# Third layer's attention: values as the stationary operand in 32-column blocks, probabilities moving, the result turned back

## The chip, the cores and the metric

One Trainium2 chip runs the same program on its 8 cores (two dies of four), each core with 4 of the 32 batches. The metric is the device time of the slowest core in microseconds (us). The engines of a core are PE (TensorE), DVE (VectorE), ACT (ScalarE), POOL (GpSimd) and SP (SyncE, which issues DMAs). Each runs its own list of instructions in order, and semaphores hold them together.

## The reference, cut to what matters

Four layers follow each other on `x` of 32 x 128 x 128; each is a cross or self attention and a feed-forward part. The change is in the attention of the third layer (`L2_xattn`), 16 heads of 8 dimensions, 128 tokens. Per batch and head the logits are multiplied by the causal mask, passed through a 3x3 convolution over (query, key), masked again, and softmaxed:

```python
q, k, v = heads(x @ Wq), heads(x @ Wk), heads(x @ Wv)     # B, 16, 128, 8
attn = jnp.einsum('bhqd,bhkd->bhqk', q, k) * scale
attn = conv3x3_per_head(jnp.where(mask, 0.0, attn), kernels)
attn = jnp.where(mask, -jnp.inf, attn)
p = jax.nn.softmax(attn, axis=-1)
out = jnp.einsum('bhqk,bhkd->bhqd', p, v)                  # the product that the change is about
out = out.transpose(0, 2, 1, 3).reshape(B, T, D) @ proj_W + proj_b
```

## The kernel before, in words

The code is one function with a list for each engine; the order of the instructions on an engine is that of the code. All data is float32 here, and one float32 matmul or weight load shows as two records in the trace (a transpose as one).

In this stage a core handles its 4 batches one after the other. `s` (0 to 3) is the batch whose logits are being made, in `NCH` = 6 steps `t`; a step works on a chunk of three 128 x 128 maps, each map holding 16 rows of queries of 8 heads. Per chunk: `scores` on PE (two chunks at once, in every second step), `keep` on DVE (mask to zero), `convolve` on PE (three matmuls of 384 columns, one step later), `less_max` on DVE (three dependent instructions: mask, maximum, subtraction), `exponential` on ACT, `turn_maps` on PE (three transposes, three steps after the scores), `turned_out` on ACT, which copies them to `PT2`, the transposed probabilities of each head (keys x queries).

When all 6 chunks of a batch are in `PT2`, `attend` multiplies them with the values. `vaug` holds for each head 8 value columns and a column of ones, so that the ninth output column is the softmax's sum. `attend` is called for the batch before, `s - 1`, in quarters of four heads by the table `ATTEND`: one quarter in step 3, two in step 4, one in step 5. Each matmul has a head's `PT2` (128 x 128) stationary and 9 columns of `vaug` moving, and writes 9 columns of bank 7 with the queries on the partitions. At the start of step 0 of the next batch DVE's `normed` takes the reciprocal of the sums and multiplies (`o`); at the end of that step PE turns `o` (`outputs`), ACT copies it (`oT`), and in step 1 PE projects it (`project2`) and DVE updates `x` (`updated`). So batches 0 and 1 are finished within the loop, in the turns of batches 2 and 3. Batches 2 and 3 are finished behind the loop, in a tail written out by hand, where the first matmuls of the next part (`up2`), the keys and values of the fourth layer's context (`context_keys`, `context_values`) and the routing of the feed-forward part (`routing` on DVE) lie between them. In the tail ACT does `gate(0, 0)` (with a table load for Silu), `context_values`, `outputs`.

The first layer's attention (the function `attend(b, half)` further up in PE's list) already has another form: the values stationary in blocks of 32 columns (`vblk0`), the probabilities moving over 128 columns, results of four pairs of heads on partitions 0, 32, 64 and 96 of bank 6, a copy to `o9` and two transposes back. L1245 is the line in the helper `mm` through which every matmul goes, L1249 that in `turn`, L837 that in ACT's `copy`; in these helpers the shapes and tile names tell the operations apart.

Of the kernel before, what the change touches and what calls it, by code (L numbers as in the profile page):

```python
# [22 lines left out]
P = 128  # L23
# [7 lines left out]
NH = 16  # L31
# [118 lines left out]
def build(nc, A, out):  # L150
    with ExitStack() as ctx:
# [80 lines left out]
        vaug = sb("vaug", [P, 2, NH, HD + 1])  # L232
# [78 lines left out]
        def context_stage(n):  # L311
# [24 lines left out]
                         taps=2 * 5, s_ps=2 * NCH, keep=2 * NCH, conv_ps=2 * NCH, biased=2 * NCH, smax=2 * NCH,  # L336
# [15 lines left out]
        def carve_l0x(*shapes):  # L352
# [30 lines left out]
        A0, PT2, qM, qT2, kT2, negm, h1_1 = carve(  # L383
            (2, NBLK, KP), (2, NH, P), (2, GBLK, HG, RB), (2, P), (2, P), (GBLK, P), (4, 2 * P), end=FOLD_AT)
# [121 lines left out]
        def normed_dve(e, s, i, u, av, hd, dst):  # L506

            s.wait(e, "av_ps", i, u + 1)
            e.reciprocal(rden[:, u, :], av[:, :, hd]).then_inc(s["rden"], 1)
            s.wait(e, "rden", i, u + 1)  # L510
            e.tensor_tensor(dst, av[:, :, 0:hd], over(rden[:, u, :], 2, hd), ALU.mult).then_inc(s["o"], 1)

# [11 lines left out]
        def av_slot(u):  # L524
            return ps[:, 6 + u, 0:NH * (HD + 1)].rearrange("p (h d) -> p h d", h=NH)

        av7 = av_slot(1)
# [51 lines left out]
        ATTEND = {3: (0,), 4: (1, 2), 5: (3,)}  # L579
# [138 lines left out]
        def _(e):  # L718
# [21 lines left out]
            def keys_in(g, h):  # L740

                if g == 0:
                    e.wait_ge(s_const, 6)
# [91 lines left out]
        def _(e):  # L835
# [105 lines left out]
            e.wait_ge(s_const, 6)  # L941
# [240 lines left out]
            context_values()  # L1182
            outputs(STEPS - 1, 1)
# [59 lines left out]
        def _(e):  # L1243
# [520 lines left out]
            e.wait_ge(s_pad, 2)  # L1764
# [147 lines left out]
            context_keys(w3x)  # L1912
            l2f.wait(e, "route", 0, 2)
# [154 lines left out]
        def _(e):  # L2068
# [71 lines left out]
            e.wait_ge(s_const, 5)  # L2140
# [61 lines left out]
            back = ps[:, 6, 2 * P:4 * P].rearrange("q (p c) -> q p c", c=VROWS)[:, :, 0:2 * (HD + 1)].rearrange("q p (j d) -> q p j d", j=2)  # L2202

            def over_sums(b):
                l0x.wait(e, "ob_ps", b, 1)
                e.reciprocal(rden0[:, :, :], back[:, :, :, HD]).then_inc(l0x["rden"], 1)

            def normed(b):
                l0x.wait(e, "rden", b, 1)
                l0x.wait(e, "oT_ps", b - 1, 1)  # L2210
                e.tensor_tensor(o0.rearrange("q (p j d) -> q p j d", p=NPAIR, j=2), back[:, :, :, 0:HD], over(rden0[:, :, :], 3, HD), ALU.mult)\
# [343 lines left out]
            e.wait_ge(s_masks, 2)  # L2555
            def values(i, u):
                l2x.wait(e, "v_ps", i, u + 1)
                e.tensor_copy(vaug[:, u, :, 0:HD], quarter(6, 3).rearrange("p (h d) -> p h d", h=NH)).then_inc(l2x["v"], 1)
# [18 lines left out]
            def normed(i, u):  # L2577
                normed_dve(e, l2x, i, u, av7, HD, o[:, u, :].rearrange("p (h d) -> p h d", h=NH))
# [189 lines left out]
        def _(e):  # L2768
# [62 lines left out]
            e.wait_ge(s_const, 5)  # L2831
# [52 lines left out]
            e.tensor_tensor(rstd[0:OWN, 0:1], veps[0:OWN, 0:1], nhalf[0:OWN, 0:1], ALU.pow).then_inc(s_kg_pool, 1)  # L2884
            for i in range(2):
# [162 lines left out]
```

## Time and profile before

| | |
|---|---|
| median of 3 runs | 647.84 us (647.45 to 651.69) |
| the profiled execution, its own time | 650.63 us |
| its span on the slowest core (core 0) | 648.8 us |
| PE busy, share of the span | 563.2 us, 87% |
| DVE, ACT, POOL busy | 382.6, 283.9, 191.1 us |

The profiled execution took 1.83 us more than its span, and 2.79 us more than the median of the runs. The stage of the change runs from about 401 to 499 us of the span of core 0. Cores differ by up to 13.5 us of span (635.3 to 648.8). Busy time of an engine is a sum over the whole span and says nothing of where it is waited for.

### The profile page before, as it was taken

To read this page: it belongs to the slowest core of one execution; us is meant where nothing else is said; L and a number is where in the kernel's file an instruction comes from. 1 tells how busy PE (TensorE), PEld (TensorE's weight loads), DVE (VectorE), ACT (ScalarE), POOL (GpSimd) and SP (SyncE) were. 2 spreads that over 40 slices of the span, in tenths; PEclk is the share of its full clock that TensorE was granted. 3 is DMA by queue.
4 is the path that set the end of the run, shared out by engine and by line. 5 is a ranking of instruction groups with operands and counts; after the bars stand their busy time and mean duration, and the time that the engine had idled before them with its cause. 6 is when DMAs were issued, how large, how long until landed. Compare 5 with 4: busy or idle time off the path is not lost.

```text
span 648.8 us, 12684 instructions; the slowest of 8 cores (635.3 to 648.8 us)
## 1 busy us (share of the span) xinstructions
PE 563.2 (87%) x4567; PEld 448.1 (69%) x4567; DVE 382.6 (59%) x1194; ACT 283.9 (44%) x670; POOL 191.1 (29%) x304
## 2 busy tenths in 40 slices
PE   3599969999984878889899878999899998789998
PEld 1367757777763668775699765666577876579897
DVE  5589758999855853349642435765655364764311
ACT  2277747778760542356512241322322214445443
POOL 4555264746420300001820033634010143240000
PEclk9799969999995985889958997999976999799999
DMA  5834433343201441362000071000000000000000
GB/s 139 204 105 108 124 89 101 80 112 80 54 3 37 150 125 45 91 208 68 1 1 1 0 225 36 0 1 2 1 0 3 9 1 1 1 2 1 1 9 9
DMA packets 40263, 36.10 MB, mean 56 GB/s; under 512 B 7773, under 2 KB 33829, under 8 KB 40074
## 3 DMA queue, kind: packets, MB, share of 16 engines
q1 hardware_dynamic: 39770, 34.94, 19.9%
q8 instruction: 37, 0.61, 0.4%
q10 hardware_dynamic: 432, 0.36, 0.2%
q14 instruction: 24, 0.20, 0.1%
HBM read 24.79 MB, written 0.26 MB: 39 GB/s over the span
## 4 chain that ended last, share of the span: by engine, by line
PE 50%; DVE 9%; ACT 4%; DMA 4%; issue 2%; POOL 1%; DVEq 0%; ACTq 0%; POOLq 0%
PE ps L1245 46%; PE ps L1249 3%; DMA arena<-bfly_dn_dram 2%; DMA arena<-bfly_up_dram 1%; DVE x L2465 1%; ACT arena L866 1%; DVE arena L2412 1%; DVE arena L2304 1%; ACT arena L837 1%; ACT arena L1032 0%; DVE arena L2505 0%; DVE st L2295 0%; DVE arena L2571 0%; DVE smx L2573 0%; POOL arena L2925 0%
## 5 line engine op out<-in xcount | busy, mean ns | idle before, releaser
L1245 PE MATMUL ps<-arena 128*77 128x128 bf16 (+11 forms) x3500 | 410.8, 299 | 27.9 <-DMA arena<-bfly_dn_dram 5.2
L1245 PEld LDWEIGHTS ps<-arena 128*128 128x128 f32 (+7 forms) x3500 | 320.9, 156 | 88.5 <-issue 36.0
L837 ACT ACTIVATE arena<-ps 128x128 f32<-128x128 f32 (+6 forms) x199 | 67.9, 369 | 69.5 <-PE ps L1249 35.3
L915 ACT ACTIVATE arena<-ps 77x512 f32<-77x512 f32 x128 | 75.1, 592 | 35.9 <-PE ps L1245 34.5
L1249 PE MATMUL ps<-eye,arena 128*128 128x128 f32 (+1 forms) x326 | 61.3, 294 | 18.5 <-DVE arena L443 9.2
L1249 PEld LDWEIGHTS ps<-eye,arena 128*128 128x128 f32 (+1 forms) x326 | 38.9, 147 | 40.4 <-issue 28.9
L2181 DVE TENSOR_REDUCE smx<-ps 128x6 f32<-128x462 f32 (+1 forms) x96 | 52.0, 571 | 0.8
L1226 ACT ACTIVATE arena<-ps,b 128x256 f32<-128x256 f32 x64 | 26.9, 471 | 25.4 <-PE ps L1245 25.0
L449 POOL TENSOR_TENSOR veps<-mv,eps 128x2 f32<-128x2 f32 (+1 forms) x12 | 2.7, 227 | 118.5 <-DVE mv L437 118.5
L2571 DVE TENSOR_TENSOR arena<-ps,arena 128x384 f32<-128x384 f32 x24 | 13.4, 557 | 31.2 <-PE ps L1245 31.1
L2093 DVE SCALAR_TENSOR_TENSOR x<-ps,comb,x 128x128 f32<-128x128 f32 x32 | 9.6, 345 | 35.6 <-PE ps L1245 35.5
L1127 ACT ACTIVATE arena<-ps 128x336 f32<-128x336 f32 (+1 forms) x40 | 12.3, 352 | 36.9 <-PE ps L1249 36.7
L1245 PE MATMUL ps<-hTall,arena 128*128 128x256 f32 x96 | 26.5, 411 | 0.9 <-ACT hTall L1060 0.9
L1137 ACT ACTIVATE arena<-arena 128x384 f32<-128x384 f32 x24 | 12.6, 525 | 32.9 <-DVE arena L2575 32.9
L1245 PE MATMUL ps<-w0x,arena 128*77 128x128 f32 (+1 forms) x128 | 24.3, 303 | 1.7 <-ACT arena L837 0.4
L1245 PE MATMUL ps<-arena,w0x 128*128 128x256 f32 (+2 forms) x44 | 19.5, 534 | 6.7 <-DMA b<-b_dram 5.8
L443 DVE TENSOR_SCALAR arena<-x,f_mv,f_rs 128x128 f32<-128x128 f32 x32 | 12.0, 415 | 22.1 <-POOL f_rs L451 22.1
L2898 POOL TENSOR_TENSOR arena<-band,kern 128x768 f32<-128x768 f32 x12 | 18.2, 1515 | 17.5 <-PE ps L1245 16.8
L1070 ACT ACTIVATE arena<-ps 77x512 f32<-77x512 f32 x16 | 9.2, 593 | 32.2 <-PE ps L1245 32.2
L1245 PEld LDWEIGHTS ps<-w0x,arena 128*77 128x77 f32 (+1 forms) x128 | 17.0, 172 | 8.9 <-ACT arena L837 7.4
L1032 ACT ACTIVATE arena<-ps 128x258 f32<-128x258 f32 (+1 forms) x24 | 10.9, 455 | 27.1 <-PE ps L1245 26.9
L1167 ACT ACTIVATE arena<-ps 128x512 f32<-128x512 f32 (+1 forms) x16 | 8.7, 542 | 29.1 <-PE ps L1245 29.1
(281 smaller groups left out, 747.9 us busy)
## 6 DMA issues: line engine op xcount, KB each, us to landing
arena<-arena SPq DMA_DIRECT2D x96, 64.0 KB, 2.1
arena<-arena SPq DMA_DIRECT2D x54, 57.8 KB
arena<-w_dram SPq DMA_DIRECT2D x8, 256.0 KB, 3.2
arena<-w_dram SPq DMA_DIRECT2D x1, 2048.0 KB, 10.6
arena<-bfly_up_dram SPq DMA_DIRECT2D x7, 256.0 KB, 3.0
arena<-bfly_dn_dram SPq DMA_DIRECT2D x7, 256.0 KB, 2.7
x<-x_dram SPq DMA_DIRECT2D x3, 512.0 KB, 5.7
arena<-wkv_dram SPq DMA_DIRECT2D x1, 1024.0 KB, 7.7
```

Source lines behind the costliest of these rows:

```text
L443: e.tensor_scalar(dst(u), src(u), mvs[0:rows, u, 0:1], rs[0:rows, u:u + 1], ALU.subtract, ALU.mult)\
L837: e.activation(out_, in_, ACT.Copy).then_inc(s[name], 1)
L915: e.activation(PT0[0:NT, b % 2, 4 * k:4 * k + 4, :].rearrange("p h q -> p (h q)"), ps[0:NT, st_bank(b, k), :], ACT.Exp, scale=HD ** -0.5). ...
L1032: e.activation(dst[:, blocks[0]:blocks[-1] + 1:blocks[1] - blocks[0], :], fold_psum(n), ACT.Copy).then_inc(s_fold, 1)
L1127: a = e.activation(dst, src, ACT.Copy)
L1137: e.activation(m, m, ACT.Exp, scale=HD ** -0.5).then_inc(l2x["p"], 1)
L1226: a = e.activation(h1_3[:, n % 2, c, :], ps[:, 2 * (n % 2) + b, (c % 2) * 2 * P:(c % 2 + 1) * 2 * P], ACT.Relu, bias=b1_3[:, n, c:c + 1])
L1245: return e.matmul(o_, lhsT, rhs, start=start, stop=stop)
L1249: return e.transpose(o_, in_, eye[0:n, 0:n])
L2181: e.tensor_reduce(smx0[:, b % 2, 2 * p0:2 * p1], ps[:, k, 0:(p1 - p0) * 2 * NT].rearrange("p (h t) -> p h t", t=NT), AX.X, ALU.max)\
L2571: e.tensor_tensor(m, chunk(2 + c % 2), negm[:, block:block + CH, :], ALU.add).then_inc(s["biased"], 1)
L2898: t(e.tensor_tensor(tap3[:, r].rearrange("p (g j) t -> p g j t", g=NG), over(over(band[:, r, :], 1, 3), 1, NG), over(kernels[:, bt(i, u), ...
```

## The change

The product of the third layer's attention is now made as in the first layer. `vaug` becomes 32 columns wide for each head: the even head of a pair has its 8 values and its one in columns 0 to 8, the odd one in columns 9 to 17, the rest is zero. `attend` runs in halves of eight heads: for each, two heads accumulate into one block of 32 partitions, four pairs side by side in the four groups of 32 partitions, 128 moving columns each. The result has the values' dimension on the partitions, so ACT copies it to SBUF (`weighted`, new, tile `o9_2`), PE turns it back with two transposes (`outputs_back`, new), and DVE normalizes from there. `attend` is called in step 3 and step 4 and no longer in step 5; `weighted` is ACT's last work of step 5, `outputs_back` PE's first of step 0. The setting of `vaug` goes from DVE at the start (one memset) to POOL in the second layer (three memsets). `normed_dve` is gone from the shared helpers, `back` and `values_in` are access patterns. In the diff `weighted` and its calls stand in ACT's list, `attend` and `outputs_back` in PE's, `normed` in DVE's; the memset taken away was among DVE's first instructions, the new ones are POOL's.

```diff
-        vaug = sb("vaug", [P, 2, NH, HD + 1])
+        vaug = sb("vaug", [P, 2, NH, VROWS])
...
-        ATTEND = {3: (0,), 4: (1, 2), 5: (3,)}
+        ATTEND = {3: (0,), 4: (1,)}
...
+        def back(bank):
+
+            return ps[:, bank, 2 * P:4 * P].rearrange("q (p c) -> q p c", c=VROWS)[:, :, 0:2 * (HD + 1)].rearrange("q p (j d) -> q p j d", j=2)
+
+        def values_in(u):
+
+            own = vaug[:, u]
+            return bass.AP(own.tensor, own.offset, [list(own.ap[0]), [2 * VROWS, NPAIR], [VROWS + HD + 1, 2], [1, HD]])
...
+            def weighted(i, u):
+                l2x.wait(e, "av_ps", i, u + 1)
+                l2x.wait(e, "ob_ps", i, u)
+                copy(o9_2, ps[:, 7, 0:2 * P], l2x, "o9")
...
                     for at in lagged(s, t, 1):
                         exponential(*at)
+                    if t == NCH - 1 and s:
+                        weighted(*of(s - 1))
...
             gate(0, 0)
             context_values()
+            weighted(STEPS - 1, 1)
             outputs(STEPS - 1, 1)
...
                 s.wait(e, "pt_act", i, NCH * (u + 1))
                 s.wait(e, "v", i, u + 1)
-                for h in range(k * NH // 4, (k + 1) * NH // 4):
-                    m = mm(av7[:, h, :], PT2[:, u, h, :], vaug[:, u, h, :])
-                if k == 3:
+                s.wait(e, "o", i, u)
+                for j in range(2):
+                    for t in range(4):
+                        h = 2 * (4 * k + t) + j
+                        m = mm(ps[VROWS * t:VROWS * (t + 1), 7, k * P:(k + 1) * P], vaug[:, u, h, :], PT2[:, u, h, :], j == 0, j == 1)
+                if k == 1:
                     m.then_inc(s["av_ps"], 1)
+
+            def outputs_back(i, u):
+                l2x.wait(e, "o9", i, u + 1)
+                for half in range(2):
+                    m = turn(ps[:, 7, (2 + half) * P:(3 + half) * P], o9_2[:, half * P:(half + 1) * P])
+                m.then_inc(l2x["ob_ps"], 1)
...
                 for t in range(NCH):
+                    if t == 0 and s >= 2:
+                        outputs_back(*of(s - 2))
...
             context_keys(w3x)
+            outputs_back(STEPS - 1, 0)
             l2f.wait(e, "route", 0, 2)
             outputs(STEPS - 1, 0)
...
             context_values(w3x)
-            for k in range(4):
+            for k in range(2):
                 attend(STEPS - 1, 1, k)
...
+            outputs_back(STEPS - 1, 1)
             up2(0, 1)
...
             def normed(i, u):
-                normed_dve(e, l2x, i, u, av7, HD, o[:, u, :].rearrange("p (h d) -> p h d", h=NH))
+                l2x.wait(e, "ob_ps", i, u + 1)
+                e.reciprocal(rden0[:, :, :], back(7)[:, :, :, HD]).then_inc(l2x["rden"], 1)
+                l2x.wait(e, "rden", i, u + 1)
+                e.tensor_tensor(o[:, u, :].rearrange("p (k j d) -> p k j d", k=NPAIR, j=2), back(7)[:, :, :, 0:HD], over(rden0[:, :, :], 3, HD), ALU.mult)\
+                    .then_inc(l2x["o"], 1)
...
-            e.memset(vaug[:, :, :, :], 1.0).then_inc(s_const, 1)
...
+            e.memset(vaug[:, :, :, :], 0.0).then_inc(s_pad, 1)
+            e.wait_ge(s_pad, 1)
+            for j in range(2):
+                e.memset(vaug[:, :, :, :].rearrange("p u (k j) c -> p (u k) j c", j=2)[:, :, j, j * (HD + 1) + HD], 1.0).then_inc(s_pad, 1)
```

PE's list around the end of batch 1's turn and the start of batch 2's. First before: the `128x9` rows are `attend`, `128x384` a convolution, `eye,arena` x3 a `turn_maps`, `128x128 x6` the scores, `eye,o` is `outputs`, `w2x,oT` `project2`.

```order
L1245 MATMUL ps<-vaug,arena 128x9 x8
L1245 MATMUL ps<-w2x,hT 128x128
L1245 MATMUL ps<-arena 128x384 x3
L1249 MATMUL ps<-eye,arena 128x128 x3
L1245 MATMUL ps<-vaug,arena 128x9 x4
L1245 MATMUL ps<-arena 128x384 x3
L1249 MATMUL ps<-eye,arena 128x128 x3
L1245 MATMUL ps<-arena 128x128 x6
L1245 MATMUL ps<-arena 128x384 x3
L1249 MATMUL ps<-eye,arena 128x128 x3
L1249 MATMUL ps<-eye,o 128x128
L1245 MATMUL ps<-w2x,oT 128x128
```

The same place after the change.

```order
L1250 MATMUL ps<-arena,vaug 32x128 x8
L1250 MATMUL ps<-w2x,hT 128x128
L1250 MATMUL ps<-arena 128x384 x3
L1254 MATMUL ps<-eye,arena 128x128 x3
L1250 MATMUL ps<-arena 128x384 x3
L1254 MATMUL ps<-eye,arena 128x128 x3
L1250 MATMUL ps<-arena 128x128 x6
L1254 MATMUL ps<-eye,arena 128x128 x2
L1250 MATMUL ps<-arena 128x384 x3
L1254 MATMUL ps<-eye,arena 128x128 x3
L1254 MATMUL ps<-eye,o 128x128
L1250 MATMUL ps<-w2x,oT 128x128
```

The quarter of `attend` between two convolutions of steps 4 and 5 is gone, and two transposes (`outputs_back`) stand between the scores and the last convolution of the batch.

ACT's list at the same border, before: `128x3x128` is `exponential`, `128x3x8x14` with or without `128x8` is `turned_out`, `oT` is `outputs`.

```order
L1137 ACTIVATE arena<-arena 128x3x128
L1127 ACTIVATE arena<-ps 128x3x8x14
L1137 ACTIVATE arena<-arena 128x3x128
L1127 ACTIVATE arena<-ps 128x3x8x14
L837 ACTIVATE oT<-ps 128x128
L1137 ACTIVATE arena<-arena 128x3x128
```

The same place after.

```order
L1139 ACTIVATE arena<-arena 128x3x128
L1129 ACTIVATE arena<-ps 128x3x8x14
L1139 ACTIVATE arena<-arena 128x3x128
L834 ACTIVATE arena<-ps 128x256
L1129 ACTIVATE arena<-ps 128x3x8x14
L834 ACTIVATE oT<-ps 128x128
L1139 ACTIVATE arena<-arena 128x3x128
```

The copy `weighted` (`128x256`) stands behind the exponential of chunk 4 of the running batch, in the order in which ACT takes them.

PE's tail before, from `context_keys` (`ctxown,w3x`) on; `w3x,ctxown` is `context_values`, `128x256 x4` an `up2`.

```order
L1245 MATMUL ps<-ctxown,w3x 128x308
L1249 MATMUL ps<-eye,o 128x128
L1245 MATMUL ps<-arena 128x256 x4
L1245 MATMUL ps<-w2x,oT 128x128
L1249 MATMUL ps<-eye,arena 128x128 x3
L1245 MATMUL ps<-w3x,ctxown 77x128 x4
L1245 MATMUL ps<-vaug,arena 128x9 x16
L1245 MATMUL ps<-arena 128x256 x4
L1249 MATMUL ps<-eye,o 128x128
```

The same after.

```order
L1250 MATMUL ps<-ctxown,w3x 128x308
L1254 MATMUL ps<-eye,arena 128x128 x2
L1254 MATMUL ps<-eye,o 128x128
L1250 MATMUL ps<-arena 128x256 x4
L1250 MATMUL ps<-w2x,oT 128x128
L1254 MATMUL ps<-eye,arena 128x128 x3
L1250 MATMUL ps<-w3x,ctxown 77x128 x4
L1250 MATMUL ps<-arena,vaug 32x128 x16
L1254 MATMUL ps<-eye,arena 128x128 x2
L1250 MATMUL ps<-arena 128x256 x4
L1254 MATMUL ps<-eye,o 128x128
```

Each of the two `outputs` has a pair of transposes ahead of it now, the second pair directly behind the last `attend`.

## Rows read from the trace of the kernel before

**Rows 1.** Spans and mean granted PE clock by core.

```profile
core 0: 648.8 us, clock 0.908
core 2: 647.5 us, clock 0.916
```

**Rows 2.** Busy PE of `attend` alone, batch 1 (window, length, busy, records, clock).

```profile
443.00:467.00 24.00, 3.67 (x32) 1.00 0.00 1
```

**Rows 3.** PE in order of time, first layer (start, us, records merged).

```profile
69.59 0.67 PE L1245 MATMUL ps<-arena 77*32 77x128 f32 x16
70.19 1.04 PE L1245 MATMUL ps<-arena,w0x 128*128 128x462 f32 x2
```

**Rows 4.** PE in order of time, border of batch 1 and batch 2.

```profile
427.51 0.96 PE L1245 MATMUL ps<-vaug,arena 128*128 128x9 f32 x8
428.32 2.18 PE L1245 MATMUL ps<-arena 128*128 128x384 f32 x6
...
430.76 3.07 PE L1245 MATMUL ps<-arena 64*128 64x128 f32 x18
433.67 0.49 PE L1249 MATMUL ps<-eye,arena 128*128 128x128 f32 x3
```

**Rows 5.** DVE and ACT at the same place, in order of time.

```profile
430.54 0.56 DVE L2571 TENSOR_TENSOR arena<-ps,arena 128x384 f32<-128x384 f32 x1 [0.95 <-PE ps L1245]
...
432.31 0.53 ACT L1137 ACTIVATE arena<-arena 128x384 f32<-128x384 f32 x1 [0.97 <-DVE arena L2575]
```

**Rows 6.** PE in order of time, the tail of the stage.

```profile
486.05 0.27 PE L1249 MATMUL ps<-eye,o 128*128 128x128 f32 x1
486.16 1.89 PE L1245 MATMUL ps<-arena 128*128 128x256 f32 x8
...
488.11 0.49 PE L1249 MATMUL ps<-eye,arena 128*128 128x128 f32 x3
...
489.31 4.17 PE L1245 MATMUL ps<-vaug,arena 128*128 128x9 f32 x32
493.33 3.76 PE L1245 MATMUL ps<-arena 128*128 128x256 f32 x8
```

**Rows 7.** ACT and DVE in the tail, in order of time.

```profile
489.19 1.28 ACT L1167 ACT_TABLE_LOAD   x1
490.48 0.60 ACT L1167 ACTIVATE arena<-ps 128x512 f32<-128x512 f32 x1
490.97 0.58 ACT L837 ACTIVATE arena<-ps 77x512 f32<-77x512 f32 x1
...
493.58 0.26 DVE L509 RECIPROCAL rden<-ps 128x16 f32<-128x16 f32 x1 [0.53 <-PE ps L1245]
493.87 0.29 DVE L511 TENSOR_TENSOR o<-ps,rden 128x128 f32<-128x128 f32 x1
...
509.59 0.38 ACT L837 ACTIVATE hT<-ps 128x256 f32<-128x256 f32 x1
```

**Rows 8.** Core 0 by windows: busy PE, PEld, DVE, ACT, POOL, then PE clock.

```profile
474.00:482.50 8.50, 8.50 (x25) 5.57 (x25) 2.39 (x6) 1.06 (x3) 2.87 (x1) 0.60 0.00 0
...
492.00:500.00 8.00, 7.03 (x25) 4.91 (x25) 3.66 (x14) 0.77 (x2) 0.12 (x1) 0.52 0.01 2
500.00:506.00 6.00, 6.00 (x20) 4.37 (x19) 2.20 (x8) 0.05 (x1) 0.90 (x2) 0.51 0.06 8
```

**Rows 9.** PE in order of time: core 0 at 370 us, core 2 at 375 us.

```profile
370.51 1.09 PE L1249 MATMUL ps<-eye,arena 128*128 128x128 f32 x8 [1.61 <-DVE arena L2505]
...
374.98 1.97 PE L1249 MATMUL ps<-eye,arena 128*128 128x128 f32 x8 [1.61 <-DVE arena L2505]
```

**Rows 10.** Windows behind these two instructions, core 0, then core 2.

```profile
370.50:375.50 5.00, 3.60 (x27) 3.09 (x28) 2.42 (x8) 1.58 (x3) 2.00 (x3) 1.00 0.00 0
...
375.00:380.00 5.00, 4.78 (x27) 4.31 (x28) 2.39 (x8) 1.47 (x3) 2.00 (x3) 0.69 0.00 0
```

**Rows 11.** POOL in order of time, its first work behind the new memsets.

```profile
301.08 0.22 POOL L2871 TENSOR_TENSOR veps<-mv,eps 128x2 f32<-128x2 f32 x1 [45.64 <-DVE mv L2298]
```

More of the change, by code:

```diff
@@ L335, in build @@
         l2x = book.stage(STEPS, stats=2, mv=2, veps=1, rstd=1, hn=2, hT_ps=2, hT=2, q_ps=2, qT=2, kT=2, qM=2, v_ps=2, v=2,
-                         taps=2 * 5, s_ps=2 * NCH, keep=2 * NCH, conv_ps=2 * NCH, biased=2 * NCH, smax=2 * NCH,
+                         taps=2 * 5, o9=2, ob_ps=2, s_ps=2 * NCH, keep=2 * NCH, conv_ps=2 * NCH, biased=2 * NCH, smax=2 * NCH,
                          s_sub=2 * NCH, p=2 * NCH, pt_ps=2 * NCH, pt_act=2 * NCH, av_ps=2, rden=2, o=2, oT_ps=2, oT=2,
@@ L381, in build @@
         ehall = o1.rearrange("p u h d -> p (u h d)")[:, 0:OWN * 2 * D].rearrange("p (b c) -> p b c", b=OWN)
-        A0, PT2, qM, qT2, kT2, negm, h1_1 = carve(
-            (2, NBLK, KP), (2, NH, P), (2, GBLK, HG, RB), (2, P), (2, P), (GBLK, P), (4, 2 * P), end=FOLD_AT)
+        A0, PT2, qM, qT2, kT2, negm, h1_1, o9_2 = carve(
+            (2, NBLK, KP), (2, NH, P), (2, GBLK, HG, RB), (2, P), (2, P), (GBLK, P), (4, 2 * P), (2 * P,), end=FFN_AT)
         taps, tap3, keepm = carve((2, NG * 3, P), (3, NG * 3, P), (GBLK, P), at=FOLD_AT)
@@ L504, in update_dve @@
                                    ALU.mult, ALU.add).then_inc(s["xup"], 1)
[L506 to L511, printed above, removed]
         LN = ("stats", "mv", "veps", "rstd")
@@ L522, in build @@
         av1 = ps[:, 4:8, 0:4 * (HD1 + 1)].rearrange("p b (h d) -> p b h d", h=4)
-        def av_slot(u):
-            return ps[:, 6 + u, 0:NH * (HD + 1)].rearrange("p (h d) -> p h d", h=NH)
-        av7 = av_slot(1)
+        def back(bank):
[3 more added lines that the diff above has]
+            return bass.AP(own.tensor, own.offset, [list(own.ap[0]), [2 * VROWS, NPAIR], [VROWS + HD + 1, 2], [1, HD]])
         def turned_group(g):
@@ L742, in keys_in @@
                 if g == 0:
-                    e.wait_ge(s_const, 6)
+                    e.wait_ge(s_const, 5)
                 if g == 1:
@@ L940, in _ @@
             queries(0)
-            e.wait_ge(s_const, 6)
+            e.wait_ge(s_const, 5)
             half_keys_in(e, 0, 1)
@@ L1763, in _ @@
             e.wait_ge(s_w["l2"], 16 * len(LOADS["l2"]))
-            e.wait_ge(s_pad, 2)
+            e.wait_ge(s_pad, 5)
             def tokens(i, u):
@@ L2136, in _ @@
             e.memset(nhalf[:, :], -0.5).then_inc(s_const, 1)
-            e.memset(vaug[:, :, :, :], 1.0).then_inc(s_const, 1)
             e.memset(eps[:, :], EPS).then_inc(s_const, 1)
             e.memset(ebase[:, :, :], math.e).then_inc(s_const, 1)
-            e.wait_ge(s_const, 5)
+            e.wait_ge(s_const, 4)
             def values(g):
@@ L2200, in shift_spread @@
                 e.tensor_copy(qrep[TROWS:P, (b // 2) % QRING, :, cols], over(shiftT[TROWS:P, :], 1, NPAIR)).then_inc(l0x["shift"], 1)
-            back = ps[:, 6, 2 * P:4 * P].rearrange("q (p c) -> q p c", c=VROWS)[:, :, 0:2 * (HD + 1)].rearrange("q p (j d) -> q p j d", j=2)
             def over_sums(b):
                 l0x.wait(e, "ob_ps", b, 1)
-                e.reciprocal(rden0[:, :, :], back[:, :, :, HD]).then_inc(l0x["rden"], 1)
+                e.reciprocal(rden0[:, :, :], back(6)[:, :, :, HD]).then_inc(l0x["rden"], 1)
             def normed(b):
@@ L2210, in normed @@
                 l0x.wait(e, "oT_ps", b - 1, 1)
-                e.tensor_tensor(o0.rearrange("q (p j d) -> q p j d", p=NPAIR, j=2), back[:, :, :, 0:HD], over(rden0[:, :, :], 3, HD), ALU.mult)\
+                e.tensor_tensor(o0.rearrange("q (p j d) -> q p j d", p=NPAIR, j=2), back(6)[:, :, :, 0:HD], over(rden0[:, :, :], 3, HD), ALU.mult)\
                     .then_inc(l0x["o"], 1)
@@ L2555, in _ @@
             e.wait_ge(s_masks, 2)
+            e.wait_ge(s_pad, 3)
             def values(i, u):
                 l2x.wait(e, "v_ps", i, u + 1)
-                e.tensor_copy(vaug[:, u, :, 0:HD], quarter(6, 3).rearrange("p (h d) -> p h d", h=NH)).then_inc(l2x["v"], 1)
+                e.tensor_copy(values_in(u), quarter(6, 3).rearrange("p (k j d) -> p k j d", k=NPAIR, j=2)).then_inc(l2x["v"], 1)
             def keep(i, u, c):
@@ L2830, in _ @@
             e.memset(zeros_of_keys(1), 0.0).then_inc(s_vinit, 1)
-            e.wait_ge(s_const, 5)
+            e.wait_ge(s_const, 4)
             front_rstd(0)
```

## Prediction

> **What bounds the kernel now.** I looked first at the spans by core [rows 1]: core 0 ends last, core 2 is 1.3 us behind it, so a gain counts only as far as core 2 gets it too. Next PE in order of time over the stage. There the reader is to see that one record starts where the last leaves off: at the border of batches 1 and 2 the quarter of `attend`, a convolution, the scores and the next convolution follow without a wait [rows 4]. DVE and ACT have waits of about 1 us each before the instructions that PE releases [rows 5]. So the stage is PE's, and an instruction less on PE shortens it until another engine's result comes late. Last I read the granted clock by windows [rows 8]: it is at about half in three stretches around the stage's end, and PE's work there takes up to twice as long.
>
> **The product itself.** `attend` of one batch keeps PE busy for 3.67 us at full clock [rows 2]. The new form is in the trace already, in the first layer: 16 records (8 matmuls, one half) take 0.67 us, and the next instruction starts 0.60 us after their start [rows 3]. Two halves make 1.20 us. The rows there have 77 partitions of contraction and here 128; column counts are equal, and I take the time of the row as it is. Bounds: 1.20 us from that row; 3.5 us if the four groups did not run side by side, since a 128-column transpose costs 0.11 us from its start to the next [rows 6] and 32 records at that pace are 3.5 us. I take 1.20, the same kind of matmul. **Saved: 2.47 us for each batch.**
>
> **What batches 0 and 1 give back, within the loop.** ACT's `weighted` is queued behind the exponential of chunk 4 of the running batch. Its data (`attend`) was ready long before, but the exponential is not: DVE starts the mask of chunk 4 at 430.54, ACT ends the exponential at 432.31 + 0.53 = 432.84 [rows 5]. The copy of 128x256 takes 0.38 [rows 7], and 0.04 passes to the next engine: PE may start `outputs_back` at 433.26. When is PE there? A convolution lasts 2.18 and the next record starts about 0.15 before its end (427.51 + 0.96 against 428.32), so it takes 2.03; from 430.76 to 433.67 scores and a convolution run, 2.91 us, so the scores end at 431.64 [rows 4]. PE then stands for **1.62 us** with the convolution queued behind the two transposes, and DVE, which waits in `normed` ahead of `keep`, has nothing that PE needs earlier. The transposes cost 2 x 0.11 = 0.22 [rows 6]. Given back: 1.84; net -0.63 per batch, twice, in the turns of batches 2 and 3: **-1.26 us**.
>
> **Batch 2** has its `attend` in the loop and the turning in the tail: -2.47. Its first half is 0.3 us shorter than the quarter it replaces (3.67 / 4 = 0.92 against 0.60), and the wait behind it for the next part's normalized tokens opens by that much: **-2.15 us**.
>
> **The tail**, in times of the profile, all unshifted. `outputs_back` of batch 2 starts where `outputs` did, 486.05 [rows 6], is issued by 486.27 and done 0.16 later; reciprocal and product take from 493.58 to 493.87 + 0.29, 0.58 us [rows 7], so `outputs` starts at 487.09: +1.04. DVE now does `normed` ahead of the last chunk's `less_max`. From mask to end of exponential pass 2.30 us (430.54 to 432.84) [rows 5]: 487.05 + 2.30 + 0.04 = 489.39, where PE's last `turn_maps` would stand ready at 488.11 + 1.04 = 489.15. So that is +1.28. Then 1.20 us to the start of `attend` [rows 6], 1.20 for it: ended at 491.79. But ACT's table load, which came 1.08 us after `turn_maps` (489.19 against 488.11), now starts at 490.47, its copy of the context 1.78 later, and ends at 492.83 [rows 7]; `weighted` +0.38, and PE may turn at 493.25. A wait of 1.46 us, two transposes, and `up2(0, 1)` starts at 493.47 where it started at 493.33 [rows 6]. **The tail costs 0.14 us**, although its `attend` is 3 us shorter.
>
> The sum at an unchanged clock: -1.26 - 2.15 + 0.14 = **-3.3 us**. Nothing else lies on the path: POOL's memsets fall in 45.64 us of idleness [rows 11], DVE's first memset goes while DVE waits for data, and `weighted` takes ACT's idle time but for the places counted.
>
> **The clock.** Core 0 runs at 0.52 and 0.51 of full clock from 492 to 506 us [rows 8]. What PE did before: 4.17 us of `attend`, 32 records of 9 columns [rows 6]. The same `up2` takes 1.89 us before it and 3.76 after [rows 6]. With 1.2 us of 128-column work in its place I expect the clock to hold there: **-1.9 us** on every core. The slow stretch from 474 to 482.5, at 0.60, [rows 8] also stands behind an `attend`; it is worth 8.5 x 0.40 = 3.4 us, on core 0 but not, as I read it, on core 2.
>
> Against this stand the three new waits of PE, of 1.5 to 1.6 us. There is a wait of exactly that kind: 1.61 us on cores 0 and 2 at the same instruction [rows 9]. Behind it core 0 stays at 1.00 and core 2 falls to 0.69 over 5 us [rows 10]. So such a wait is a toss-up; a fall costs from 5 x 0.31 = 1.55 us to 3.4 us. Three tosses, and a median slowest core takes more than the mean: I put **+3 us**.
>
> The Trainium skill ("TensorE: Matmul & The Clock Gate", Part 1: The HAM clock gate) says that the clock follows how busy the engine has been lately, and starts low. By that rule, as the records here show `attend` busy throughout, the tail would not gain its 1.9 us and only the new waits would count.
>
> **How it stands to the runs.** In the profiled execution (650.63, 1.83 over its span) core 0 would come to 650.63 - 3.3 - 1.9 - 3.4 + 3 = 645.0, core 2 to 649.3 - 3.3 - 1.9 + 3 = 647.1. So the slowest goes down by 3.5. The median of the runs, 647.84, is 2.79 lower; if core 0's early slow stretch was missing in it, the saving is 2.2. Between 644.3 and 645.6 I say **645.0 us**.
>
> **Rivals.**
>
> *The clock holds everywhere.* Then the 6 us at 0.51 behind 500 [rows 8] also go, 2.9 us, and no new wait costs: 647.84 - 3.3 - 1.9 - 2.9 = 639.7. For it: the 9-column work has gone from just ahead of every slow stretch here. Against: small matmuls and a wait precede 500 on their own, and core 2's fall [rows 10]. 0.16.
>
> *The waits take the clock (slower).* Every new wait of 1.5 us lets the clock fall, and the tail's fall stays: -3.3 + 3 x 1.55 to 3 x 3.4 gives 649.2 to 654.7, say 652. For it: core 2; against: core 0 [rows 10]. It decides from two falls on per core. 0.13. It is what the rule of the skill above would lead to.
>
> *Going over between array shapes costs.* 14 changes to and from 32-column blocks; if each let the engine run empty, 0.15 (the overlap of two records, [rows 4]), that is 2.1 us: 647.1. Against it: the row of the first layer has the change back to a full-width matmul within its 0.60 us, and the next record starts before the end of the last [rows 3]. 0.12. The Trainium skill ("TensorEngine Tiling (Array Packing)", Key Properties) says that changing the tiling mode drains the engine, which speaks against this change; by it the sum at unchanged clock would be -1.2 rather than -3.3.
>
> *The change does not do what it says.* The four groups run one after another: 3.5 us a batch, nothing saved, 1.84 lost twice, the tail 0.9 worse: about 652. Against it: [rows 3]. 0.04.
>
> The forecast has 0.55. From 640.0 to 650.5 lie it, the drains, and the first part of the falls; left out are most of the clock's best case and the rest of the falls, 0.2. A measurement of this kernel tells about 1% (6.5 us) from nothing: below 641.4 lies the best case and little else, 0.17; above 654.3 the end of the falls, 0.04; between, 0.79.
>
> **What would show it.** Half an `attend` of 16 records at 0.6 to 0.7 us; one PE wait of about 1.6 us for ACT's copy before the transposes at each of the two borders, and one of about 1.5 in the tail; `up2(0, 1)` at 1.9 us; the borders of batches 0.6 us closer. The prediction is wrong if the copy is served before the exponential is due (no wait: 3 us more gained), if the clock falls behind most waits, or if DVE's later `keep` holds the next convolution.

## The result, and the profile after

The changed kernel takes 643.42 us (median of 20 runs, 638.38 to 691.41) against 649.58 us for the kernel before in 20 runs. The ratio is **0.9896, 95% interval 0.9861 to 0.9931**: about 6.7 us less (4.5 to 9.0), where the forecast was 2.8 us less. The ratios here and below leave out runs in which the cores of one die were slower at a lower clock, while the values by stage come from one profiled run of each kernel, which was such a run in five of the experiments.

The spans, after, for the cores of [rows 1], and the core that now ends last:

```profile
core 0: 623.5 us, clock 0.940
core 2: 635.2 us, clock 0.919
core 5: 645.6 us, clock 0.900
```

Whole spans scatter by 22 us over the cores of one execution, so the comparison below is by stage. I took from PE's records, on each core, the times between fixed instructions of the stage: the first scores, the context's keys (in the tail), the last batch's `attend`, `up2(0, 1)`, the first and second pair of `weights` (`of_expert`), and the two transposes of the next part's tokens. Median of 8 cores, us (core 0 of the profile before, the slowest, in brackets). The first scores of core 0 before are at 390.7 us, so the stage is counted from further ahead than the 401 us given for it above:

| stretch | before | after |
|---|---|---|
| loop: first scores to context's keys | 91.83 (94.83) | 88.52 |
| context's keys to last `attend` | 3.78 (3.78) | 5.13 |
| last `attend` to `up2(0, 1)` | 3.79 (4.02) | 2.82 |
| `up2(0, 1)` to first `weights` | 4.37 (5.06) | 2.79 |
| first to second `weights` | 1.31 (1.53) | 1.31 |
| second `weights` to next tokens | 7.83 (8.98) | 6.17 |
| all | 112.81 (118.20) | 107.10 |

Each column is a median of its own, so the rows do not quite add up to the last one. Behind the next tokens a core takes 139 to 140 us, before and after; up to its first scores it takes 383 to 395 us before and 378 to 398 after. The stage saves 5.7 us in the median and 118.20 - 106.74 = 11.5 us on core 0, and the 6.7 us of the total lie between; how they come about on the slowest core of each run, no profile shows.

The product itself, PE busy in `attend` of one batch, for [rows 2]:

```profile
450.00:474.00 24.00, 1.29 (x32) 1.00 0.01 1
```

PE at the border of batches 1 and 2 on core 5, for [rows 4]. A half of `attend` starts at 431.72 and the next matmul 0.57 us later, as in the first layer [rows 3]; the quarter in step 5 is gone; PE stands 1.46 us ahead of the two transposes.

```profile
431.72 0.64 PE L1250 MATMUL ps<-arena,vaug 128*32 128x128 f32 x16
432.29 0.49 PE L1250 MATMUL ps<-w2x,hT 128*128 128x128 f32 x2
...
437.24 0.94 PE L1250 MATMUL ps<-arena 64*128 64x128 f32 x12
439.64 0.44 PE L1254 MATMUL ps<-eye,arena 128*128 128x128 f32 x2 [1.46 <-ACT arena L834]
439.92 2.10 PE L1250 MATMUL ps<-arena 128*128 128x384 f32 x6
```

DVE and ACT there, for [rows 5]: the mask of chunk 4, its exponential, and directly behind it the copy of 128x256 for which PE waits; then `normed`.

```profile
437.02 0.56 DVE L2587 TENSOR_TENSOR arena<-ps,arena 128x384 f32<-128x384 f32 x1
...
438.80 0.53 ACT L1139 ACTIVATE arena<-arena 128x384 f32<-128x384 f32 x1 [0.97 <-DVE arena L2591]
439.23 0.37 ACT L834 ACTIVATE arena<-ps 128x256 f32<-128x256 f32 x1
...
440.12 0.26 DVE L2595 RECIPROCAL rden<-ps 128x16 f32<-128x16 f32 x1 [1.36 <-PE ps L1254]
```

PE in the tail of core 5, for [rows 6]: a wait of 0.77 for `o`, one of 1.49 behind `attend`, and `up2(0, 1)` in 1.89 us where it took 3.76.

```profile
488.25 0.38 PE L1254 MATMUL ps<-eye,arena 128*128 128x128 f32 x2
489.40 0.30 PE L1254 MATMUL ps<-eye,o 128*128 128x128 f32 x1 [0.77 <-DVE o L2597]
489.54 1.95 PE L1250 MATMUL ps<-arena 128*128 128x256 f32 x8
...
491.55 0.51 PE L1254 MATMUL ps<-eye,arena 128*128 128x128 f32 x3
...
492.86 1.08 PE L1250 MATMUL ps<-arena,vaug 128*32 128x128 f32 x32
495.43 0.41 PE L1254 MATMUL ps<-eye,arena 128*128 128x128 f32 x2 [1.49 <-ACT arena L834]
495.68 1.89 PE L1250 MATMUL ps<-arena 128*128 128x256 f32 x8
...
500.08 2.89 PE L1250 MATMUL ps<-arena 128*128 128x128 f32 x16
```

The windows of core 5, for [rows 8] (busy PE, PEld, DVE, ACT, POOL, then PE's clock). The clock is 1.00 from 413 to 506 us, in spite of the four waits.

```profile
413.00:474.00 61.00, 53.59 (x341) 34.53 (x340) 41.09 (x81) 19.38 (x54) 24.07 (x16) 1.00 0.00 1
474.00:492.00 18.00, 16.18 (x108) 11.15 (x109) 10.72 (x25) 7.04 (x20) 2.90 (x1) 1.00 0.00 0
492.00:500.00 8.00, 5.43 (x60) 3.89 (x58) 6.79 (x29) 3.93 (x8) 0.12 (x1) 1.00 0.01 2
500.00:506.00 6.00, 6.00 (x37) 4.97 (x36) 3.44 (x9) 0.60 (x1) 0.89 (x2) 1.00 0.06 8
```

Around its first scores every core has a slow stretch, before and after the change; on core 5 it ends at about 407 us. Behind that one there is, on the 8 cores of this profile, one more before 530 us, on core 6 from 489 to 493. Before, every core had slow stretches in the tail, and cores 0 and 3 one more from about 474.

In what follows, a fall "behind" an instruction or a wait begins within 2 us of its end, before or after. The *late slow stretch* is the one about the second pair of `weights`; it makes the way from there to the next tokens 7.8 us or more instead of 6.17.

### The profile page after: what moved, and what is told of

Same layout as the page of the kernel before. It is cut to its first block, busy times and chain, and to the rows that moved or that the text cites. A ratio compares the mean times of both kernels' runs of the same rounds, so it can differ in the third digit from the quotient of the medians.

```text
span 645.6 us, 12703 instructions; the slowest of 8 cores (623.5 to 645.6 us)
## 1 busy us (share of the span) xinstructions
PE 560.0 (87%) x4575; PEld 444.7 (69%) x4575; DVE 384.9 (60%) x1193; ACT 285.3 (44%) x674; POOL 192.1 (30%) x307
## 4 chain that ended last, share of the span: by engine, by line
PE 48%; DVE 9%; ACT 5%; DMA 3%; issue 3%; POOL 1%; DVEq 0%; ACTq 0%; POOLq 0%
PE ps L1250 45%; PE ps L1254 3%; DMA arena<-bfly_up_dram 2%; DMA arena<-bfly_dn_dram 2%; DVE x L2480 1%; ACT arena L863 1%; ACT arena L834 1%; DVE arena L2587 1%; DVE smx L2589 1%; DVE arena L2319 1%; DVE arena L2427 1%; ACT arena L1029 0%; ACT arena L1129 0%; DVE arena L2591 0%; POOL arena L2949 0%
## 5 line engine op out<-in xcount | busy, mean ns | idle before, releaser
L1250 PEld LDWEIGHTS ps<-arena 128*128 128x128 f32 (+7 forms) x3500 | 326.6, 158 | 82.0 <-issue 31.9
L834 ACT ACTIVATE arena<-ps 128x128 f32<-128x128 f32 (+6 forms) x203 | 69.4, 369 | 66.0 <-PE ps L1254 37.8
L1254 PE MATMUL ps<-eye,arena 128*128 128x128 f32 (+1 forms) x334 | 64.9, 302 | 23.0 <-DVE arena L443 8.3
L1254 PEld LDWEIGHTS ps<-eye,arena 128*128 128x128 f32 (+1 forms) x334 | 41.2, 151 | 45.2 <-issue 28.8
L1250 PE MATMUL ps<-arena,w0x 128*128 128x256 f32 (+2 forms) x44 | 20.9, 569 | 9.5 <-DMA b<-b_dram 5.9
L1250 PEld LDWEIGHTS ps<-hTall,arena 128*128 128x128 f32 x96 | 17.9, 203 | 4.1 <-ACT hTall L1057 1.2
```

The lines of the kernel that those rows point to most:

```text
L834: e.activation(out_, in_, ACT.Copy).then_inc(s[name], 1)
L1250: return e.matmul(o_, lhsT, rhs, start=start, stop=stop)
L1254: return e.transpose(o_, in_, eye[0:n, 0:n])
```

## The experiments

The schedule had come out nearly as reckoned. Open was the clock. **Theory A**: it fell behind the 9-column products, and PE's new waits of about 1.5 us do not lower it. **Theory B**, the prediction's: such a wait is a toss-up. Each kernel was compared with the kernel before on its chip; its stage is read as in the table above, which is sharper than the total (median over 8 cores of one profile; total of the table).

### The changed kernel again

> The changed kernel once more, as the yardstick of this group. Both theories: 0.990 of the kernel before (0.986 to 0.993). Theory A (the clock fell behind the 9-column products, and short waits of PE do not lower it): clock 1.00 from the stage's start to 506 us on nearly every core, in spite of three PE waits of 0.8 to 1.5 us. Theory B (a wait of 1.5 us is a toss-up for the clock, as the prediction had it): a fall behind about every second of these waits, on some cores.

Measured 0.9879 (0.9814 to 0.9944), stage 107.48 us. Behind the one at the stage's start, no core had a slow stretch before 530 us. A later group, on another chip, had it once more:

> The changed kernel a third time, as the yardstick of this group: 0.988 to 0.990 of the kernel before, no slow stretch between the stage's start and 530 us but on one core in sixteen.

Measured 0.9806 (0.9741 to 0.9870), stage 106.75 us, one core of eight with the late slow stretch. So in three profiles 24 cores went through 3 waits of about 1.5 us each: **no fall came behind any of the 72**, and the late stretch showed on 2 of 24, more than 5 us behind the last of these waits. Theory B falls for waits of this size in this place.

It does not fall for short waits everywhere. The prediction had taken its toss-up from the wait of 1.61 us ahead of eight transposes, on two cores [rows 9]. The transposes take 1.09 us at full clock. In the profile of the kernel before they took 1.97 us on six of eight cores, and in the three profiles of the changed kernel 1.97 us on 22 cores and 1.65 on one of 24. So that wait comes with a fall in 29 of 32 cases, also where the clock had been full ahead of it, as on core 5 before:

```profile
362.66 1.97 PE L1249 MATMUL ps<-eye,arena 128*128 128x128 f32 x8 [1.61 <-DVE arena L2505]
```

```profile
358.00:362.00 4.00, 3.05 (x27) 2.84 (x25) 1.55 (x4) 0.00 (x0) 0.00 (x0) 1.00 0.00 0
363.00:366.00 3.00, 2.95 (x14) 2.45 (x12) 2.06 (x6) 1.08 (x2) 1.77 (x3) 0.50 0.00 0
```

Between 1.61 us there and 1.46 to 1.50 us here the length differs little and the work around it a great deal. Which of the two decides was not tried.

### The loop's waits taken away

```diff
+                    if t == NCH - 1 and s:
+                        weighted(*of(s - 1))
                     for at in lagged(s, t, 1):
                         exponential(*at)
-                    if t == NCH - 1 and s:
-                        weighted(*of(s - 1))
```

> ACT's copy of the result goes ahead of the exponential in step 5, all else as changed. Both theories: PE's two waits of 1.46 us at the borders vanish, the stage is 2.9 us shorter, 0.985 to 0.986 of the kernel before. Theory B adds up to 2 us more, since two chances for a fall of the clock go. A rival on the schedule: the exponential comes 0.4 us later and PE waits for the probabilities instead; then about as the changed kernel, 0.990.

Measured 0.9891 (0.9837 to 0.9945). The same border on core 4: PE goes from the scores straight into the transposes.

```profile
417.56 0.94 PE L1250 MATMUL ps<-arena 64*128 64x128 f32 x12
418.45 0.44 PE L1254 MATMUL ps<-eye,arena 128*128 128x128 f32 x2
418.73 2.10 PE L1250 MATMUL ps<-arena 128*128 128x384 f32 x6
```

The loop is 85.43 us, 3.1 shorter than in the changed kernel (88.52) and 3.8 than in its repetition: the wait was ACT's order, and the exponential behind the copy delays nobody. But the late slow stretch came back on 5 of 8 cores, three of one die and two of the other (7.84 us to the next tokens instead of 6.17), although the tail's instructions and waits are the same to 0.02 us. That took 1.7 us back there; the total (0.9891 against 0.9879) shows no gain over the changed kernel. The rest of the shorter stage, 105.0 against 107.5 us, is too small for the total to show.

### Only the tail's product old, only the loop's product old

In both, `attend` of the chosen batches has the old operands, taken out of the new `vaug` (its 9 columns that are not zero), and neither the copy nor the transposes back. In place of the copy ACT has an instruction on a single column.

```diff
+                if bt(i, u) in OLD:
+                    for h in range(8 * k, 8 * (k + 1)):
+                        m = mm(av7[:, h, :], PT2[:, u, h, :], vaug[:, u, h, (h % 2) * (HD + 1):(h % 2 + 1) * (HD + 1)])
```

> Only the last batch, in the tail, has the old product back (probabilities stationary, 9 columns moving); the first three keep the new one. Theory A: the two slow stretches of the tail (4 us each, just behind the product and from about 500) are back on all cores, the block of 8 up-projection records takes 3.4 to 3.8 us instead of 1.9 and the next block of 16 takes 4.5 instead of 2.9; 3.5 to 5 us longer than the changed kernel, 0.996 of the kernel before. Theory B: the wait in the tail goes, the clock is no worse than in the changed kernel, and the time is the same within 1 us.

Measured 0.9948 (0.9901 to 0.9995), the changed kernel in the same group 0.9879. The two intervals overlap, so the total leaves it open, and the stage decides: 109.05 us in the median, 113.9 on cores 1, 2 and 4. On those three the clock fell at the end of the product, which took 4.17 us instead of 3.67 [rows 2]; on core 1 like this (PE, then a window with its clock of 0.53):

```profile
482.62 4.17 PE L1254 MATMUL ps<-vaug,arena 128*128 128x9 f32 x32
486.64 3.76 PE L1254 MATMUL ps<-arena 128*128 128x256 f32 x8
...
493.75 5.49 PE L1254 MATMUL ps<-arena 128*128 128x128 f32 x16
```

```profile
487.00:500.00 13.00, 12.02 (x39) 8.10 (x39) 4.98 (x15) 1.36 (x3) 1.01 (x3) 0.53 0.03 4
```

On the other five the block of 9-column products passed at full clock, on core 0 like this, and only the second slow stretch came.

```profile
476.07 3.65 PE L1254 MATMUL ps<-vaug,arena 128*128 128x9 f32 x32
```

The second came on all 8 cores, against 2 of 24 with the new product in this place. So the old product does cost clock here. Theory A is right in kind and too strong in number: 3 of 8, not 8 of 8, for the first. The three cores are those whose loop took 89.3 us; on the other five it took 88.0 to 88.6, as the slow stretch at the stage's start ended earlier on them. That speaks for the moment as a second condition; it was not tried by itself.

> The mirror image: batches 0 to 2 have the old product (in two halves of eight heads), only the last batch in the tail the new one. Theory A: the tail keeps its clock of 1.00, the loop loses the 3.4 us that the new product saved there, and now and then a core has a slow stretch in the loop behind a product; 0.996 of the kernel before. Theory B: the two waits in the loop are gone and with them chances of a fall; the time is at most 2 us above the changed kernel, 0.993.

Measured 0.9998 (0.9948 to 1.0048), stage 111.72 us: loop 93.30, 4.8 more than the changed kernel's, tail at full clock up to the first `weights` on all cores, the late stretch on 6 of 8. In the loop every core has a slow stretch behind a product, six of them behind the first half and cores 3 and 5 behind both halves of the third batch; for instance core 0 (PE, then windows):

```profile
408.02 1.95 PE L1254 MATMUL ps<-vaug,arena 128*128 128x9 f32 x16 [0.62 <-ACT arena L1133]
409.82 0.93 PE L1254 MATMUL ps<-hT,w2x 128*128 128x128 f32 x4
410.55 3.59 PE L1254 MATMUL ps<-arena 128*128 128x384 f32 x6
```

```profile
402.00:409.00 7.00, 6.38 (x40) 4.28 (x38) 6.79 (x12) 2.66 (x9) 6.69 (x5) 1.00 0.00 0
409.00:414.00 5.00, 5.00 (x20) 3.40 (x20) 0.31 (x1) 0.85 (x3) 3.64 (x2) 0.66 0.01 3
```

Here a half of eight heads is 1.8 us of 9-column work in a row, right behind a wait of 0.62; in the kernel before that place had a quarter of four heads, and the loop kept its clock on six cores. Eight heads in a row are not enough by themselves: the kernel before has them too, once in each batch without a wait ahead, and of these 24 blocks only two have a slow stretch right behind (cores 0 and 3, third batch). On core 0 the convolution behind the first of them runs at full clock (2.10 us, where it took 3.59 above):

```profile
423.13 1.95 PE L1245 MATMUL ps<-vaug,arena 128*128 128x9 f32 x16
...
425.24 2.10 PE L1245 MATMUL ps<-arena 128*128 128x384 f32 x6
```

Of such blocks 48 passed in this run, with 10 slow stretches right behind one. Theory A's tail held up to the late stretch, and its price of the loop was too low by 1.4 us.

### Longer waits

The changed kernel with three useless copies of 512 columns on ACT ahead of each copy of batches 0 to 2.

```diff
+                if bt(i, u) < 3:
+                    for dst in (sg2[:, 0], sg2[:, 1], h1_2[:, 0])[:3]:
+                        e.activation(dst, ps[:, 7, :], ACT.Copy)
```

> The changed kernel, and ahead of each of the loop's copies (batches 0 and 1; batch 2's is turned back later) ACT does three copies of 512 columns that nobody needs, so that PE's waits at the borders grow from 1.46 to about 3.3 us. Theory A, for which short waits are harmless and longer ones not, as before the stage, where a wait of 2.6 us stands next to a slow stretch on all cores: the clock falls behind these waits on most cores, and the loop grows by 3.6 us of waiting and about 1.5 to 3.5 us for each fall. If no wait of this size lowers the clock, the loop grows by 3.6 us alone.

A single run, 649.41 us. PE's waits at the borders are now 2.93 us, and **every one of the 8 cores** has a slow stretch behind the second of them, five of them behind the first too. The loop is 95.54 us in the median (92.6 to 99.6). Core 5, PE and windows:

```profile
456.54 0.44 PE L1257 MATMUL ps<-eye,arena 128*128 128x128 f32 x2 [2.93 <-ACT arena L834]
456.81 3.12 PE L1253 MATMUL ps<-arena 128*128 128x384 f32 x6
```

```profile
450.00:456.00 6.00, 3.61 (x25) 2.39 (x23) 3.81 (x7) 3.32 (x8) 0.00 (x0) 1.00 0.00 0
456.00:462.00 6.00, 4.96 (x16) 2.97 (x17) 2.98 (x7) 1.37 (x5) 0.00 (x0) 0.72 0.00 0
```

So Theory B's mechanism exists in this place too, at twice the length: 2.93 us lowered the clock on all cores at least once, 1.46 us on none. Of the 7.0 us by which the loop grew, 2.9 are the longer waits.

### The tail's waits moved

```diff
+            weighted(STEPS - 1, 1)
             gate(0, 0)
             context_values()
-            weighted(STEPS - 1, 1)
...
+            outputs_back(STEPS - 1, 0)
             l2x.wait(e, "biased", STEPS - 1, 2 * NCH - 1)
             context_keys(w3x)
-            outputs_back(STEPS - 1, 0)
```

> Only the tail is touched: ACT copies the last batch's result ahead of the Silu table load and the gate, and PE turns batch 2's result back ahead of the context's keys. Both theories: the tail's waits of 1.49 and 0.77 us shrink to about 0.5 and 0.3, from the context's keys to the second up-projection 6.5 to 7 us instead of 7.95, 0.988 of the kernel before. What differs is the clock behind it: if the slow stretch from about 500 us depends on the moment at which PE's thin work there comes, a shift by 1.3 us can bring it back on some cores (the stretch to the next part's tokens 7.8 instead of 6.2 us); if only the work counts, it stays away.

Measured 0.9956 (0.9917 to 0.9995), stage 110.34 us: slower than the changed kernel, against the expectation. The second edit did what it should (context's keys to `attend` 4.39 instead of 5.13). The first made it worse: the wait behind `attend` grew from 1.49 to 2.94 us. ACT on core 0 shows why. `weighted` (473.69) now waits for `attend`, so against `attend` the table load, the gate and the context's copy (475.88, 77x512) come 1.77 us later, and PE has a wait for that copy (`c3.wait_end(e, "vall")`) ahead of the transposes. The wait grows by 1.45 us, as the result's copy no longer stands behind the context's.

```profile
473.69 0.39 ACT L834 ACTIVATE arena<-ps 128x256 f32<-128x256 f32 x1 [1.38 <-PE ps L1250]
474.09 1.28 ACT L1171 ACT_TABLE_LOAD   x1
475.39 0.60 ACT L1171 ACTIVATE arena<-ps 128x512 f32<-128x512 f32 x1
475.88 0.58 ACT L834 ACTIVATE arena<-ps 77x512 f32<-77x512 f32 x1
```

Behind this wait of 2.94 us four of eight cores fell at once, and all eight have the late stretch. The two edits together with the loop's:

> The copy ahead of the exponential in the loop, and both edits of the tail. By the schedule 2.9 + 1.3 us shorter than the changed kernel, 0.983 of the kernel before; if the slow stretch from about 500 comes back as it did when only the loop's waits went, 1.7 us of that are lost and it is 0.986.

Measured 0.9856 (0.9774 to 0.9939), stage 106.31 us, 105.7 to 110.7 over the cores, with the same 2.94 us and falls on six of eight right behind it. Core 0 is one of the two without, and has the late stretch (4.55 us where full clock gives 2.89):

```profile
469.78 1.08 PE L1250 MATMUL ps<-arena,vaug 128*32 128x128 f32 x32
473.80 0.41 PE L1254 MATMUL ps<-eye,arena 128*128 128x128 f32 x2 [2.94 <-ACT arena L834]
...
478.45 4.55 PE L1250 MATMUL ps<-arena 128*128 128x128 f32 x16
```

### Work put into the late wait

```diff
             project2(STEPS - 1, 1)
             weights(0, 0)
+            for _ in range(2):
+                mm(ps[:, 7, 2 * P:4 * P], wgate2[:, 0:P], both(hTs[:, 0:2, :]))
```

> As the run before it (all waits moved), and two matmuls of 256 columns whose result nobody reads are put on PE where it otherwise waits 0.93 us for the last update of x in the tail. If the late slow stretch comes from the thin work of PE there (transposes, two small products and the wait), it is gone on most cores: the stretch to the next part's tokens 6.2 us; up to 1.7 us faster than without them. If it comes from something else (the moment alone, the other cores), it stays, and the extra matmuls cost 0 to 0.3 us.

Measured 0.9882 (0.9826 to 0.9937), stage 105.26 us. Of its eight cores, four had no fall behind the 2.94 us wait; none of these four had the late stretch, where the two such cores without the added matmuls both had it, and the four of the run with the tail's waits alone too. At full clock the filled place costs 0.07 us (1.38 instead of 1.31), on three of the cores that had fallen 1.0 us (2.54 instead of 1.53). That points to PE's thin work there as a part of the cause; so few cores don't prove it, and the total (0.9882 against 0.9856) shows no gain.

### ACT's order in the tail

```diff
-            gate(0, 0)
             context_values()
             weighted(STEPS - 1, 1)
+            gate(0, 0)
```

This is on top of the loop's edit and the earlier `outputs_back`.

> The copy goes ahead of the exponential in the loop; in the tail PE turns batch 2's result back ahead of the context's keys, and ACT does the copy of the context's values and the copy of the result ahead of the Silu table load. If the 2.9 us wait of the two runs with the result's copy alone moved came from the context's copy behind the table load, the tail's wait falls to about 0.5 us, from the last product to the second up-projection 1.8 us (2.8 in the changed kernel), and behind it no slow stretch comes at once. Schedule: 2.9 + 0.7 + 1.0 us shorter than the changed kernel; a late slow stretch on half of the cores may take 1.7 back: 0.983 of the kernel before. If the wait came from something else, it stays near 2.9 us.

Measured 0.9802 (0.9743 to 0.9862), the changed kernel in the same group 0.9806. The stage is 103.06 us, 3.7 less than the changed kernel of the group. From `attend` to `up2(0, 1)` 1.92 instead of 2.82: the wait came from the context's copy behind the table load, as supposed. `up2` to the first `weights` now takes 3.57 instead of 2.79, since `outputs` reaches DVE's `normed` before it is ready; that gives 0.8 of the 0.9 us back. Core 4 had the late slow stretch (9.19 us), the other seven had none, with PE's thin work in its place on all. So that work alone does not bring it.

> The same with the two unread matmuls of 256 columns in PE's late wait. If PE's thin work there makes the late slow stretch, no core has it (6.2 us to the next part's tokens on all), and it is 0.981 of the kernel before; if not, as the run without them.

Measured 0.9767 (0.9703 to 0.9831), stage 103.16 us, and behind the slow stretch at the stage's start no core had one before 520 us. Core 1, PE's tail:

```profile
482.38 1.08 PE L1250 MATMUL ps<-arena,vaug 128*32 128x128 f32 x32
484.06 0.41 PE L1254 MATMUL ps<-eye,arena 128*128 128x128 f32 x2 [0.59 <-ACT arena L834]
484.31 1.89 PE L1250 MATMUL ps<-arena 128*128 128x256 f32 x8
...
489.57 2.89 PE L1250 MATMUL ps<-arena 128*128 128x128 f32 x16
```

The fill adds nothing that one could see here: 0 of 8 against 1 of 8 cores. In the stage both versions are 3.6 us shorter than the changed kernel in the median, and shorter than each of its 24 cores on every core but one; in the total their intervals overlap with its own, so by time of the whole they are not shown to be faster.

## Why the prediction was right or wrong, point by point

**The product**: reckoned 1.20 us for a batch, measured 1.29 us busy, 0.57 us from the start of a half to the next instruction. Right. The contraction over 128 instead of 77 partitions cost nothing. The rival that the four groups run one after another is out. The rival of the array's shapes is not borne out either: at 9 of the 14 changes, as behind the half shown above, the next record starts 0.06 to 0.08 us before the end of the last. The other five lie in waits of 0.58 to 1.49 us, where a gap could not be seen. Where the Trainium skill ("TensorEngine Tiling (Array Packing)", Key Properties) has a change of mode drain the engine, no gap of 0.15 us is there at those nine.

**The borders**: wait 1.62 reckoned, 1.46 measured, for the named reason, which the run without it shows. Of the difference of 0.16, ACT's start of the copy 0.10 before the exponential's recorded end makes the most; 0.06 are left. The loop as a whole: -3.4 reckoned (two borders and batch 2), 91.83 - 88.52 = 3.3 measured.

**The tail**: +1.28 reckoned up to `attend`, +1.35 measured; the wait behind it 1.46 reckoned, 1.49 measured; against core 0, +0.14 reckoned and 5.13 + 2.82 - 7.80 = 0.15 measured. The sum fits core 0, in part by luck. The old `attend` of 4.17 us that it takes away holds 0.5 us of slow clock (3.67 at full clock [rows 2]), so this is not the sum at an unchanged clock that it is called. With 3.51 us from `attend` to `up2(0, 1)`, as on the five cores at full clock of the run with the tail's product old, the schedule of the tail costs 5.13 + 2.82 - 3.78 - 3.51 = 0.66 us, and 0.5 us more belong to the clock's side. One of the reasons was incomplete, too: I named the result's copy as what PE waits for. PE also waits for the context's copy at the same point, and moving the one without the other lengthened the wait by 1.45 us.

**The clock at `up2(0, 1)`**: -1.9 reckoned, 5.06 - 2.79 = 2.3 on core 0 and 1.6 in the median measured. Right in size. The run with only the tail's product old shows the cause on 3 of 8 cores; that the other five kept their clock with the same product means that the product alone is not the whole cause.

**The clock behind the new waits** is the step that failed: "I put +3 us". It measured 0: no fall behind 72 waits. The evidence was one wait on two cores, in another stage, with other work around it. Read on all cores, that wait was no toss-up in its own place (29 of 32), so the mistake was not in its price but in carrying it over to this place.

**The late slow stretch** was left in the forecast and put only into the best case, at 2.9 us on core 0 (6 x 0.49). It went on 7 of 8 cores, worth 8.98 - 6.17 = 2.8 us on core 0 and 1.7 in the median.

With these two put right the reckoning is -3.3 - 1.9 - 1.7 to 2.9, so -6.9 to -8.1 by the profile, and the extra slow stretch of cores 0 and 3 (3.0 us measured, 3.4 reckoned) comes on top where it occurs. Measured: -6.7. By stage it is 5.7 us in the median and 11.5 on core 0, where this reckoning gives 6.9 and, with the early slow stretch, 11.1. So what happened is nearly the rival *the clock holds everywhere*, to which I gave 0.16. That 643.4 us lies in the stated range (640.0 to 650.5) says little for the sum: the saving is more than twice the one forecast, and the range was wide enough for it.

The rule of the Trainium skill ("TensorE: Matmul & The Clock Gate", Part 1: The HAM clock gate), that the clock follows how busy the engine has been lately, agrees with the waits of 2.93 us (8 of 8 cores). The 72 short waits without a fall do not speak against it; I had read it as if any wait counted. It does not fit the old `attend` in the tail if busy means what the trace calls busy: in the run with the tail's product old the clock fell within that block on three cores, and the block is recorded as busy throughout. My conclusion from it, that the tail would not gain its 1.9 us, did not come true.

## What to carry to other kernels

When a product has few moving columns and its block is long, try it with the operands swapped. Here that took PE's time for a batch from 3.67 to 1.29 us, and in the tail it took away slow stretches of PE's clock behind the product. Before adding a copy to an in-order engine, look at everything in that list ahead of it and behind it, and at every wait that the reader has at the same point: the recorded releaser is the last one only. And judge a change by the stage's time on each core: here stretches of the tail repeat to 0.02 us at equal clock and the stage's median to 0.7 us (106.75 to 107.48), while whole runs of one kernel scatter by 9 us and more (638.4 to 647.4 and up). Before carrying a price over from another stage, read it on all cores.

## What was not expected of the hardware

With the same instructions and the same waits in the tail, the late slow stretch came on 2 of 24 cores in the changed kernel and on 5 of 8 when the loop ahead was 3 us shorter. So the moment at which thin work comes seems to decide too, and a saving of 3 us upstream cost 1.7 us downstream. With the tail reordered on top of the shorter loop it came on 1 of 8. What sets that moment was not tried.

Falls behind PE's waits, by length and place:

| wait | place | falls |
|---|---|---|
| 1.46 to 1.50 us | this stage, changed kernel | 0 of 72 |
| 1.61 us | ahead of eight transposes [rows 9], four profiles | 29 of 32 |
| 2.93 us | borders of the batches | 5 of 8 at the first, 8 of 8 at the second |
| 2.94 us | tail, behind 1.08 us of products | 4, 6 and 4 of 8 |

A wait a tenth longer in other surroundings went from never to nearly always. The length alone does not tell what a wait costs in clock.
